# One product per five nodes, thirty nodes copied per bank: how the adjacency of a graph layer is built on TensorE

**Profile.** The page is one execution under the profiler, slowest core; times in us unless marked ns, Lnnn a source line. Parts: engine busy times, 40 slices in busy tenths (PEclk is TensorE's granted clock), DMA queues, the critical chain, the costliest instruction groups (busy, mean ns, idle before and its releaser), DMA issues. The chain is left out here.

```text
span 1907.0 us, 34432 instructions
## 1 busy us (share of the span) xinstructions
PE 1557.8 (82%) x10941; PEld 1058.3 (55%) x10942; DVE 1104.1 (58%) x3885; ACT 824.5 (43%) x1557; POOL 984.3 (52%) x1085
## 2 busy tenths in 40 slices
PE   7344989878988899897588888888977998958998
PEld 7322545444544459795255545454555665536776
DVE  8664767756766666673022333333247676767775
ACT  5432434333433345573123332222138776745665
POOL 2433566656666600155566666666312455555776
PEclk9566999989999999899699999899989999978999
DMA  9253455545555530046577888788558733349993
GB/s 330 54 196 104 162 161 182 164 156 163 174 170 160 164 111 11 0 163 203 166 243 251 287 284 292 265 281 268 181 157 282 267 140 140 138 179 240 276 282 88
DMA packets 206713, 359.14 MB, mean 188 GB/s; under 512 B 30484, under 2 KB 132959, under 8 KB 206312
## 3 DMA queue, kind: packets, MB, share of 16 engines
q1 hardware_dynamic: 154072, 223.72, 35.8%
q0 software_dynamic: 44432, 126.17, 21.1%
q10 hardware_dynamic: 8064, 7.46, 1.8%
HBM read 228.46 MB, written 129.72 MB: 188 GB/s over the span
## 5 line engine op out<-in xcount | busy, mean ns | idle before, releaser
L1335 POOL DMA_INDIRECT grows<-table_dram,gsrc x663 | 643.4, 971 | 432.1 <-issue 188.6
L1267 PE MATMUL ps<-table,adj 128*128 128x512 f16 x2891 | 747.2, 397 | 47.4 <-issue 42.6
L1267 PEld LDWEIGHTS ps<-table,adj 128*128 128x128 f16 x2891 | 392.0, 144 | 257.2 <-issue 95.3
L977 DVE TENSOR_SCALAR oh_r<-iota_r,keyrem 127x128 f16<-127x128 f16 x780 | 206.5, 268 | 135.6 <-PE ps L994 68.5
L1010 ACT ACTIVATE adj<-ps 128x735 f16<-128x735 uint8 (+1 forms) x270 | 190.1, 749 | 205.7 <-PE ps L994 133.4
L978 DVE TENSOR_SCALAR oh_k<-iota_k,keyrem 127x98 f16<-127x98 f16 (+1 forms) x780 | 251.1, 325 | 0.0
L1088 DVE SCALAR_TENSOR_TENSOR tmp_d<-ps,roots,tmp_d 128x256 f32<-128x256 f32 x30 | 14.5, 484 | 294.5 <-ACT tmp_d L1294 201.9
L1216 PE MATMUL ps<-grows,oh_g 128*128 128x512 f16 x663 | 165.1, 384 | 0.9 <-DMA grows<-table_dram,gsrc 0.9
L994 PE MATMUL ps<-oh_k,oh_r 128*128 128x98 f16 x780 | 91.3, 203 | 85.9 <-issue 33.5
L2557 PE MATMUL ps<-wd,h_hi 128*128 x896 | 152.0, 275 | 10.7 <-DVE h_lo L2604 10.7
L994 PEld LDWEIGHTS ps<-oh_k,oh_r 128*128 128x128 f16 x780 | 71.9, 101 | 124.4 <-issue 75.9
(11 more groups left out here) (419 smaller groups left out, 2985.5 us busy)
## 6 DMA issues: line engine op xcount, KB each, us to landing
kept<-sorted_h SPq DMA_DIRECT2D x224, 128.0 KB
adj_dram<-adj SPq DMA_DIRECT2D x60, 367.5 KB
adj<-adj_dram SPq DMA_DIRECT2D x56, 367.5 KB
adj_dram<-adj SPq DMA_DIRECT2D x30, 551.2 KB
cv_raw<-fwd SPq DMA_DIRECT2D x64, 256.0 KB
adj<-adj_dram SPq DMA_DIRECT2D x28, 551.2 KB
table_dram<-table SPq DMA_DIRECT2D x13, 896.0 KB, 4.1
grows<-table_dram,gsrc POOLq DMA_INDIRECT x663
```

Of the source, the lines that this page charges most:

```text
L977: dve.tensor_scalar(a.oh_r[some, n % OHR, i % ROLES, :], m.iota_r[some, :], m.keyrem[some, 1, j, w:w + 1], None, ALU.is_equal)
L1267: last = pe.matmul(acc, adj[:, :, c], table[:, c, :], start=c == 0, stop=c == NT - 1)
L1335: pool.indirect_dma_start(m.grows[:, n % GR, j, :], None, m.table_dram, bass.IndirectOffsetOnAxis(ap=m.gsrc[:, g, part * BT + j:part * BT ...
```

**Starting point.**

| | before |
|---|---|
| time, median of 3 | 1639.76 us |
| lowest, highest | 1639.61, 1640.67 us |
| span of the profiled execution | 1907.0 us |
| mean granted TensorE clock | 0.920 |
| TensorE busy | 1557.8 us (82%) |
| VectorE busy | 1104.1 us (58%) |
| ScalarE busy | 824.5 us (43%) |
| GpSimd busy | 984.3 us (52%) |

**Computes.**

```python
def _gcn_conv(x, W, row, col, n_nodes):
    xl = x @ W.T
    deg = segment_sum(ones, col, n_nodes)            # with self loops
    dis = where(deg > 0, deg ** (-0.5), 0.0)
    msg = xl[row] * (dis[row] * dis[col])[:, None]
    return segment_sum(msg, col, n_nodes)

h = relu(batchnorm(_gcn_conv(layernorm(x), W1, row, col, n)))
h = batchnorm(_gcn_conv(h, W2, row, col, n))
x = x + relu(h + layernorm(x))
# then x = x + ffn(layernorm(x)), eight experts of 1024 hidden units
```

**Patch.** A group's first window is one product over all 245 words of the group (its one-hot is zero beyond its own 98 columns), and the two others add to it in the same bank: three products (245, 147 and 98 columns) where five were. Two groups (a unit) share one of three banks, and ScalarE copies 30 nodes at once. There are six one-hot buffers where four were, three buffers of gathered one-hots where four were, and up to four groups are built earlier in the first four blocks (ten groups a block there). The self loops are added in other pieces, and `tmp_d` has its own place in each aggregation.

```diff
+UNIT = 2
+UPB = -(-GPB // UNIT)
+UNITS = 3
+KEY_AT = (0, KEYS, KEYS + 3 * NT)
+KEY_COLS = KEYS + 5 * NT
-SPOTS = (0, 1, 3, 4, 6, 7, 9, 10, 12)
-AHEAD = len(SPOTS)
+SPOTS = (0, 1, 3, 4, 6, 7, 9, 10, 12, 13)
+AHEAD = GPB
+EXTRA = 4
-OHR = 4
+OHR = 6
-GOR = 4
+GOR = 3
...
-        dve.memset(m.agg.oh_k[96:P, :, :, NT:], BASEONE)
-        dve.memset(m.agg.oh_k[96:P, :, 0, 0:NT], BASEONE)
-        dve.memset(m.agg.oh_k[96:P, :, 1:, 0:NT], 0.0)
+        dve.memset(m.agg.oh_k[96:P, :, 0:KEYS], BASEONE)
+        dve.memset(m.agg.oh_k[96:P, :, KEYS:], 0.0).then_inc(s_under, 1)
+        dve.wait_ge(s_under, 1)
+        dve.memset(m.agg.oh_k[0:P - 1, :, 2 * NT:KEYS], 0.0)
...
-    return range(min(GPB + AHEAD * step, GPB * NADJ), min(GPB + AHEAD * (step + 1), GPB * NADJ))
+    start = lambda k: min(GPB + AHEAD * k + min(k, EXTRA), GPB * NADJ)
+    return range(start(step), start(step + 1))
-PIECES = ((0, 30, 1), (30, 75, 4), (75, 105, 6), (105, P, GPB - 1))
+PIECES = ((0, 30, 0), (30, 60, 1), (60, 90, 2), (90, P, UPB - 1))
...
+def unit_of(n):
+    q, g = divmod(n, GPB)
+    return UPB * q + g // UNIT, g % UNIT == 0, g % UNIT == UNIT - 1 or g == GPB - 1
 def build_group(pe, m, n):
     a, g = m.agg, n % GPB
+    unit, opens, closes = unit_of(n)
     pe.wait_ge(a.s_oh, n + 1)
-    if n >= 3:
-        pe.wait_ge(a.s_adj, n - 2)
-    bank, made = m.ps[:, n % 3, :], 0
+    if opens and unit >= UNITS:
+        pe.wait_ge(a.s_adj, unit - UNITS + 1)
     for i in windows_of(g):
-        rows, keys, (c0, c1) = a.oh_r[:, n % OHR, i % ROLES, :], a.oh_k[:, n % OHR, i % ROLES, :], span(i)
-        if made > c0:
-            pe.matmul(bank[:, c0:made], rows, keys[:, 0:made - c0], start=False, stop=True)
-        last = pe.matmul(bank[:, made:c1], rows, keys[:, made - c0:c1 - c0], start=True, stop=i == windows_of(g)[-1])
-        made = c1
+        at, (c0, c1) = KEY_AT[i % ROLES], span(i) if i % ROLES else (0, KEYS)
+        col = g % UNIT * KEYS
+        last = pe.matmul(m.ps[:, unit % UNITS, col + c0:col + c1], a.oh_r[:, n % OHR, i % ROLES, :], a.oh_k[:, n % OHR, at:at + c1 - c0],
+                         start=opens and i == windows_of(g)[0], stop=closes and i == windows_of(g)[-1])
     last.then_inc(a.s_build, 1)
 def keep_built(act, m, n):
     a = m.agg
     q, g = divmod(n, GPB)
-    if g == 0 and q >= 3:
+    unit, _, closes = unit_of(n)
+    if not closes:
+        return
+    g0 = g - g % UNIT
+    if g0 == 0 and q >= 3:
         act.wait_ge(a.s_kept[q % 3], 16 * NPIECE * (q // 3))
     act.wait_ge(a.s_build, n + 1)
...
 def loops_after(dve, m, n):
     q, g = divmod(n, GPB)
-    if g == 0 and q > 1:
-        self_loops(dve, m, q - 1, 2)
-    if g == 2 and q > 1:
-        self_loops(dve, m, q - 1, 3)
-    if g in (4, 7):
-        self_loops(dve, m, q, (4, 7).index(g))
+    if g in (1, 3) and q > 1:
+        self_loops(dve, m, q - 1, 2 + (1, 3).index(g))
+    if g in (5, 7):
+        self_loops(dve, m, q, (5, 7).index(g))
```

More of the change, by code:

```diff
@@ L61 @@
 GR = 6
-GOR = 4
+RING_AT = 5792
+GOR = 3
 XT = 16
@@ L289, in prepare @@
     assert take.next <= m.r2
-    take = Place(m, m.work)
+    take = Place(m, m.work - KI * NSB * 24)
     nodes, nodeh = take("nodes", [P, NT], F32), take("nodeh", [P, NT], F32)
@@ L308, in prepare @@
     shift, gain = take("t1_shift", [P, NT], F32), take("t1_gain", [P, NT], F32)
-    assert take.next <= m.work + 8192
+    assert take.next <= m.work + RING_AT
     S = m.short_sem
-    s_xd = S("a_xd")
+    s_xd, s_under = S("a_xd"), S("a_under")
     s_pad, s_dst, s_src, s_words, s_rows, s_kept = (S("a_" + n) for n in ("pad", "dst", "src", "words", "rows", "kept"))
@@ L788 @@
 assert all(groups_of(i).stop <= GPB * (PLACE[i] + 3) for i in range(DENSE[0]))
+assert all(len(groups_of(i)) <= len(SPOTS) for i in range(DENSE[0]))
 def window(w):
@@ L805, in aggregate_tensors @@
     take = Place(m, m.work)
-    m.oh_g, m.tmp_d = take("oh_g", [P, GOR, BT, P], F16), take("tmp_d", [P, 2, C], F32)
+    m.oh_g, tmp_d2 = take("oh_g", [P, GOR, BT, P], F16), take("tmp_d2", [P, 2, C], F32)
     x_at = take.next
-    a.oh_r, a.oh_k = take("oh_r", [P, OHR, ROLES, P], F16), take("oh_k", [P, OHR, ROLES, 3 * NT], F16)
+    m.tmp_d = (m.at("tmp_d1", m.work - KI * NSB * 24, [P, 2, C], F32), tmp_d2)
+    take = Place(m, m.work + RING_AT)
+    a.oh_r, a.oh_k = take("oh_r", [P, OHR, ROLES, P], F16), take("oh_k", [P, OHR, KEY_COLS], F16)
     take = Place(m, m.r5 + PARTR * 2048)
@@ L817, in aggregate_tensors @@
     a.first, a.sel, a.pick = take("x_first", [P, NT], F32), take("x_sel", [P, NT], F32), take("x_pick", [P, NT], F32)
-    a.tmp = m.tmp_d
     assert take.next <= m.r5 + PACK * WJ * WP * 4
@@ L977, in one_hots @@
         dve.tensor_scalar(a.oh_r[some, n % OHR, i % ROLES, :], m.iota_r[some, :], m.keyrem[some, 1, j, w:w + 1], None, ALU.is_equal)
-        last = dve.tensor_scalar(a.oh_k[some, n % OHR, i % ROLES, 0:c1 - c0], m.iota_k[some, c0:c1], m.keyrem[some, 0, j, w:w + 1],
+        at = KEY_AT[i % ROLES]
+        last = dve.tensor_scalar(a.oh_k[some, n % OHR, at:at + c1 - c0], m.iota_k[some, c0:c1], m.keyrem[some, 0, j, w:w + 1],
                                  m.keyrem[some, 2, j, w:w + 1], ALU.is_equal, ALU.mult)
     last.then_inc(a.s_oh, 1)
+def unit_of(n):
+    q, g = divmod(n, GPB)
+    return UPB * q + g // UNIT, g % UNIT == 0, g % UNIT == UNIT - 1 or g == GPB - 1
 def build_group(pe, m, n):
     a, g = m.agg, n % GPB
+    unit, opens, closes = unit_of(n)
     pe.wait_ge(a.s_oh, n + 1)
-    if n >= 3:
-        pe.wait_ge(a.s_adj, n - 2)
-    bank, made = m.ps[:, n % 3, :], 0
+    if opens and unit >= UNITS:
+        pe.wait_ge(a.s_adj, unit - UNITS + 1)
     for i in windows_of(g):
-        rows, keys, (c0, c1) = a.oh_r[:, n % OHR, i % ROLES, :], a.oh_k[:, n % OHR, i % ROLES, :], span(i)
-        if made > c0:
-            pe.matmul(bank[:, c0:made], rows, keys[:, 0:made - c0], start=False, stop=True)
-        last = pe.matmul(bank[:, made:c1], rows, keys[:, made - c0:c1 - c0], start=True, stop=i == windows_of(g)[-1])
-        made = c1
+        at, (c0, c1) = KEY_AT[i % ROLES], span(i) if i % ROLES else (0, KEYS)
+        col = g % UNIT * KEYS
+        last = pe.matmul(m.ps[:, unit % UNITS, col + c0:col + c1], a.oh_r[:, n % OHR, i % ROLES, :], a.oh_k[:, n % OHR, at:at + c1 - c0],
+                         start=opens and i == windows_of(g)[0], stop=closes and i == windows_of(g)[-1])
     last.then_inc(a.s_build, 1)
@@ L1002, in keep_built @@
     q, g = divmod(n, GPB)
-    if g == 0 and q >= 3:
+    unit, _, closes = unit_of(n)
[3 more added lines that the diff above has]
+    if g0 == 0 and q >= 3:
         act.wait_ge(a.s_kept[q % 3], 16 * NPIECE * (q // 3))
     act.wait_ge(a.s_build, n + 1)
-    counts = m.ps[:, n % 3, 0:KEYS].bitcast(U8).rearrange("r (g c k) -> r g k c", c=NT, k=4)
-    d0 = ROLES * WIN * g
-    whole, rest = divmod(min(ROLES * WIN, P - d0), PACK)
+    d0 = ROLES * WIN * g0
+    nodes = min(UNIT * ROLES * WIN, P - d0)
+    whole, rest = divmod(nodes, PACK)
+    counts = m.ps[:, unit % UNITS, 0:UNIT * KEYS].bitcast(U8).rearrange("r (g c k) -> r g k c", c=NT, k=4)
     to = lambda at, wide, k: m.adj[:, q % 3, d0 + at:d0 + at + wide * k, :].rearrange("r (g k) c -> r g k c", k=k)
@@ L1019, in self_loops @@
     d0, d1, last = PIECES[piece]
-    dve.wait_ge(a.s_adj, GPB * q + last + 1)
+    dve.wait_ge(a.s_adj, UPB * q + last + 1)
     diag = m.adj[:, q % 3, d0:d1, ORDER[q]]
@@ L1027, in loops_after @@
     q, g = divmod(n, GPB)
-    if g == 0 and q > 1:
-        self_loops(dve, m, q - 1, 2)
-    if g == 2 and q > 1:
-        self_loops(dve, m, q - 1, 3)
-    if g in (4, 7):
-        self_loops(dve, m, q, (4, 7).index(g))
+    if g in (1, 3) and q > 1:
+        self_loops(dve, m, q - 1, 2 + (1, 3).index(g))
+    if g in (5, 7):
+        self_loops(dve, m, q, (5, 7).index(g))
 def aggregate(nc, m, args, second, table, agg, dis, lead=None):
     a = m.agg
+    tmp_d = m.tmp_d[second]
     p = Plan(second)
@@ L1087, in v_dense_out @@
         dve.wait_ge(a.s_dhi, blk0 + i + 1)
-        dve.scalar_tensor_tensor(m.tmp_d[:, i % 2, :], m.ps[:, 3 + i % 2, 0:C], dis[:, b:b + 1], m.tmp_d[:, i % 2, :],
+        dve.scalar_tensor_tensor(tmp_d[:, i % 2, :], m.ps[:, 3 + i % 2, 0:C], dis[:, b:b + 1], tmp_d[:, i % 2, :],
                                  ALU.mult, ALU.add).then_inc(a.s_dev, 1)
@@ L1192, in each @@
             dve.wait_ge(a.x_mm, it + 1)
-            link(dve.tensor_scalar(a.tmp[:, 0, :], m.ps[:, 3, C:2 * C], a.dis[:, 0:1], None, ALU.mult), 18)
-            link(dve.scalar_tensor_tensor(a.tmp[:, 0, :], m.ps[:, 3, 0:C], a.dis[:, 0:1], a.tmp[:, 0, :], ALU.mult, ALU.add), 19)
+            link(dve.tensor_scalar(tmp_d[:, 0, :], m.ps[:, 3, C:2 * C], a.dis[:, 0:1], None, ALU.mult), 18)
+            link(dve.scalar_tensor_tensor(tmp_d[:, 0, :], m.ps[:, 3, 0:C], a.dis[:, 0:1], tmp_d[:, 0, :], ALU.mult, ALU.add), 19)
             dve.sem_inc(a.x_tmp, 1)
@@ L1227, in turn_dense @@
         for h in range(KC):
```

(6 more changed lines are left out.)

**Forecast.** The prediction took TensorE as nearly full in the first aggregation, with short waits left to win. From 1639.8 us it took 27 us for half those waits and added 1 us for zeroing: 1614 us, range 1590 to 1637 us.

**Effect.** Slower: a run takes 0.74% more time than it did.

The changed kernel takes 1652.46 us (median of four, 1650.71 to 1653.09) against 1639.72 us: a ratio of 1.0074 with the 95% interval 1.006 to 1.0088, so 12.7 us slower.

The account below looks back on a forecast made before the run.

Parts of the forecast that it names:

- Half of 53.5 us of short waits can be won: First aggregation: TensorE's short waits at builds and the dense result total 53.5 us; half credited as gain, 27 us.
- VectorE's 68.5 us of waits for builds: VectorE waits 68.5 us for builds to free its one-hot buffers, so with more buffers it can run ahead.
- Five small products and three wide ones are even: TensorE's builds: five products take about 0.21 us, three of 490 columns 0.207 us, so the products bring nothing.
- The opposite case: TensorE's builds paced by columns: 147 more for 260 groups cost 16 us, giving 1656 us; slower by over 0.2%: 0.12.
- the double copy makes waits: Part of the slower case: ScalarE's copy for two groups makes waits instead of removing them; no separate size given.
- A copy of 1470 elements takes 1.38 us and is no gain by itself: ScalarE's copy out of the bank: about 1.38 us instead of 1.56; no gain by itself, ScalarE busy under half the time.
- Zeroing the larger buffer adds about 1 us: Early zeroing of the larger one-hot buffer: adds about 1 us to the kernel's time.

Follow-up runs that it names:

- narrow kernel: The changed kernel with three products of 98, 147 and 98 columns instead of 245, 147 and 98, counts landing in wrong words: 1638.86 us, 0.9995 of before.

**Why the prediction was wrong.**

The prediction was 1614 us, in a range of 1590 to 1637 us, with a chance of 0.80 for faster; measured were 1652.46 us, slower by 0.74%.

The main cause of the loss: TensorE is full through the dense stage of the first aggregation (busy 60.00 of 60.00 us in every window from 160 to 520 us), with five products a group or with three, and three products of 245, 147 and 98 columns hold it longer than five of 343 columns in all. The changed kernel with five products put back ran at 1.0028 of the time before instead of 1.0074, and the kernel before with three products alone at 1.0048: 7.5 and 7.9 us by these ratios, and the traces show that stage 7.2 us longer (448.1 to 455.3 us). The rest of the loss, 4.6 us by the ratio of the kernel with five products, is outside that stage: it went away when the longer fills of the one-hot buffers were moved out of the start.

Point by point:

- **"Half of 53.5 us of short waits can be won", 27 us: this step failed.** It took the waits before TensorE's build products (26.4, 8.3 and 3.5 us) and before its transposes (15.3 us) for the kernel's own. They stood in a trace whose span was 1907.0 us where the kernel takes 1639.7 us. In a second trace of the same program, of 1639.1 us, TensorE is busy 60.00 of 60.00 us in every window from 160 to 520 us, and from 60 to 580 us those waits come to about 5 us, the start's apart. VectorE's 68.5 us of waits for builds, taken as the sign that it could run ahead, were 6.2 us in the second trace of before and gone in the changed kernel, and nothing was won by it. There was nothing to win by building further ahead: the term is zero. The sign was already there: the span of the first trace was never set against the timed runs, 267 us shorter. Of the stretch, 143.5 us lie in the dense stage (591.6 us there, 448.1 us in the second trace), and the block, read as 17.85 us, takes 15.4 us.
- **"Five small products and three wide ones are even", 0.21 us each: mis-sized, with the sign of the result in it.** From the first product to the next dense one, five take 0.17 us and three 0.22 us; with the dense ones between, a round takes 1.07 us before and 1.10 us after. The prediction got five products as a round less four times the mean spacing of dense ones (0.216 us), which put the 0.04 us by which four dense products there take longer than that on the build; the three wide ones it got from their columns alone, without such a part. Taken the same way as the five, they are 1.10 less 0.86, or 0.24 us, where 0.207 us was reckoned. (The 0.216 us is right by the starts, but is not 3.87 us over 17, which is 0.228: the row's length has the modelled end of the last one in it.) The 240 rounds of a group of three windows, eight in each of 30 blocks, are 7.2 us at 0.03 us each, near what the stage's length shows.
- **The opposite case** (147 columns more at 0.42 ns for 260 groups, 16 us, 1656 us) had the mechanism of the columns. That its time came near the measured one is in part luck: it put 16 us on the products, where they cost about 7.5 us, and had nothing for the start, where about 4.6 us were lost. It left out that two products fewer give something back: three products of 98, 147 and 98 columns took 0.15 us a build and 14.9 us less in the stage than the wide three (440.4 against 455.3 us), and five products of the same 343 columns only 7.4 us less. So the wide first product costs 14.9 us and the two fewer products return 7.5 us. Its other half, that the double copy makes waits, did not happen.
- **"A copy of 1470 elements takes 1.38 us and is no gain by itself": right.** It took 1.40 us; ScalarE's copies fell from 270 to 150, and with five products put back the stage is as long as before (448.0 and 448.1 us).
- **"Zeroing the larger buffer adds about 1 us": mis-sized.** The fills before the first real work of VectorE grew from 3.3 to 6.1 us (next row at 7.27 and 10.23 us), since six buffers are filled instead of four and the wide keys need zeros of their own (0.79 us). The first dense product came 2.9 us later in the changed kernel, and 3.8 us later in the one with five products. Moving all these fills of the kernel with five products behind, into places where VectorE had waits of 2.1 and 3.1 us, brought that product from 114.9 to 110.3 us and the time from 1.0028 to 1.0000 of before.

What the Trainium skill says beside this: TensorE: Matmul & The Clock Gate, section "Wait — 56ns, not 53.3ns?", puts the distance of matmul starts at the columns at 2.4 GHz plus about 2.5 ns, and never under about 25 ns. Estimated by that, three products are 212 ns, five are 162 ns and the narrow three 150 ns; the traces show about 220, 170 and 150 ns at a granted clock of 1.00, the higher level, and so the same order. PSUM — Partial Sum Buffer, section "The four PSUM rules", says that the first matmul of a group clears the written bits of its bank and that later ones add where a bit is set and overwrite where it is clear. No run here tests that by itself. By it, a first product over the whole group lets all later ones add. By it, too, the wide product would not be needed: a second product of 147 columns would add onto the 49 words that the first has written and overwrite the rest. That kernel would be one of three products of 98, 147 and 98 columns with right counts; it was not tried.

Left open: the sizes of the fills alone were not tried with everything else as before, so how the 4.6 us divide between more buffers and the wider key buffer is not known. Nor were the fills of the kernel before moved alone; since they are 3.3 us of its start too, it might gain as well, and the part of the 4.6 us that is due to the growth of the fills is not measured by itself. In the kernel with five products the first dense product came 0.9 us later than in the changed one (114.9 and 114.0 us), though the fills end at the same place (next row at 10.26 and 10.23 us); this is not explained. In the kernel before with three products alone the fills also grew, by 0.8 us at the next row (8.10 against 7.27 us), and the first dense product moved by 0.1 us, so a short delay there is absorbed. The traces' spans differ by 9.6 us where the times differ by 12.7 us; these two profiled executions were themselves timed at 1650.71 and 1641.26 us, 9.5 us apart, so the 3 us between are spread of single executions. The same spread hides part of the narrow kernel's gain: by its trace the stage is 7.7 us shorter than before's and starts 3.2 us later, 4.5 us gained, while its median time is that of before within 0.1%; where the rest went in the other executions is not known.

**What to carry to other kernels.**

On an engine that is full, count what an instruction holds, not how many there are: two matmuls fewer a group gave back 7.5 us here and the 147 columns paid for them cost 14.9 us. Set the span of a trace against the timed runs before its waits are believed; where it is longer by more than the prize, as by 268 us here, the waits may be the trace's, while the rates between neighbouring starts held (1.07 us a round in both traces). More buffers brought nothing here, where the engine that they were to feed did not wait, and what fills them once stood on the path of the start.

**What the runs showed of the hardware.**

- Narrow matmuls with a weight load each follow one another far closer than their rows' modelled 0.18 to 0.21 us: five of 98, 49, 98, 49 and 49 columns in 0.17 us. In these five, one with 98 columns held TensorE for 0.04 to 0.05 us, one with 49 for about 0.03 us, so half the columns saved only a third of the time.
- A fill on VectorE costs by its columns and hardly by its partitions: 882 columns in 127 partitions took 0.79 us, 1470 in 32 partitions 1.28 us, 0.9 ns a column in both.
- A copy of bytes out of a bank on ScalarE scaled with its elements: 294, 735 and 1470 of them took 0.42, 0.78 and 1.40 us, so two in one saved 0.16 us of 1.56.
